# Second chunk's residual added by VectorE, and one-source comparisons for the narrow chunk, in the expert stage of an image network

## The edit

The second chunk of every expert (`k % GR == 1`) is added by VectorE, as the last expert's three chunks already were, and GpSimd only sends it; the semaphore counts follow. The narrow chunk's three comparisons, which took their second factor from a broadcast column in memory, become the same operations with constants that the wide chunks use; the column and its three writes go.

```diff
+BY_POOL = [k for k in range(TB1) if k % GR != 1]
...
-    eps = sb("eps", [P, 6])
+    eps = sb("eps", [P, 3])
...
+    def dve_adds(turn, k):
+        return k % GR == 1 or (isinstance(turn, int) and turn == E // 2 - 1 and k >= GR)
...
-                    if not last or k < GR:
+                    if not dve_adds(E // 2 - 1 if last else j, k):
                         pool.wait_ge(z_ok, TB1 * j + k + 1)
                         if not first or k >= 2:
                             pool.wait_ge(out_ok[p], j * (16 * SENT[p]) + 16 * sent[p])
                         nc.gpsimd.tensor_tensor(zo[:, p, 0:w], z2[:, p, 0:w], rB[q][:, k0:k0 + w, 0:C],
                                                 ALU.add).then_inc(zo_ok, 1)
-                        pool.wait_ge(zo_ok, TB1 * j + k + 1)
+                        pool.wait_ge(zo_ok, 4 * j + BY_POOL.index(k) + 1)
                     else:
-                        pool.wait_ge(added_ok, k - GR + 1)
+                        pool.wait_ge(added_ok, 2 * j + 1 + (k - GR + 1 if last and k >= GR else k // GR))
...
-            def z2_free(n):
-                if isinstance(n, int) and n == GR * E - 1:
-                    dve.wait_ge(added_ok, 1)
-                else:
-                    dve.wait_ge(zo_ok, n - 1)
-
-            def bound(i, w):
-                return eps[:, 3 + i:4 + i].unsqueeze(2).to_broadcast([P, w, C])
-
-            def add_rest(n, k):
+            def z2_free(turn, k):
+                back = (turn, k - 2) if k >= 2 else (turn - 1, k - 2 + TB1)
+                if not dve_adds(*back):
+                    dve.wait_ge(zo_ok, 4 * back[0] + BY_POOL.index(back[1]) + 1)
+
+            def add_rest(n, turn, k):
                 q, k0, w, p = k // GR, k % GR * TPB, WIDTH[k % GR] // P, k % 2
                 dve.wait_ge(z_ok, n + 1)
-                dve.wait_ge(out_ok[p], (E // 2 - 1) * (16 * SENT[p]) + 16 * sum(WIDTH[m % GR] // P for m in range(p, k, 2)))
+                if since(turn, 1) or k >= 2:
+                    dve.wait_ge(out_ok[p], turn * (16 * SENT[p]) + 16 * sum(WIDTH[m % GR] // P for m in range(p, k, 2)))
                 tt(zo[:, p, 0:w], z2[:, p, 0:w], rB[q][:, k0:k0 + w, 0:C], ALU.add).then_inc(added_ok, 1)
...
-                elif step == 1 and w < TPB:
-                    dve.wait_ge(z1_ok, n + 1)
-                    stt(z4[:, 0:w], a, 0.0, bound(0, w), ALU.is_lt, ALU.mult)
-                    stt(z3[:, 0:w], a, 0.0, bound(2, w), ALU.mult, ALU.is_equal)
-                    if not first:
-                        z2_free(n)
-                    stt(z2[:, p, 0:w], a, 0.0, bound(1, w), ALU.is_gt, ALU.mult).then_inc(zs_ok, 1)
                 elif step == 1:
...
-                        guard(step, TB1 * j + k - back, j if k >= back else j - 1, (k - back) % TB1, first and k - back < 2)
-                        if last and step == 3 and k - back >= GR:
-                            add_rest(TB1 * j + k - back, k - back)
+                        turn, kk = j if k >= back else j - 1, (k - back) % TB1
+                        guard(step, TB1 * j + k - back, turn, kk, first and k - back < 2)
+                        if step == 3 and dve_adds(turn, kk):
+                            add_rest(TB1 * j + k - back, turn, kk)
```

More of the change, by code:

```diff
@@ L1063, in constants @@
                 nc.vector.memset(carry[:], 0.0).then_inc(slot_ok, 1)
-                for i, v in enumerate((-BIG, BIG, 0.0)):
-                    nc.vector.memset(eps[:, 3 + i:4 + i], v)
                 ch(nc.vector.memset(scanm[:], 1.0))
@@ L1560, in guard @@
                     if not first:
-                        z2_free(n)
+                        z2_free(turn, k)
                     ts(z2[:, p, 0:w], a, 0.0, BIG, ALU.is_gt, ALU.mult).then_inc(zs_ok, 1)
@@ L1598, in _ @@
                 guard(step, GR * E - 2, E // 2 - 1, TB1 - 2, False)
-            add_rest(GR * E - 2, TB1 - 2)
+            add_rest(GR * E - 2, E // 2 - 1, TB1 - 2)
             for step in range(4):
                 guard(step, GR * E - 1, E // 2 - 1, TB1 - 1, False)
-            add_rest(GR * E - 1, TB1 - 1)
+            add_rest(GR * E - 1, E // 2 - 1, TB1 - 1)
         @block.tensor
```

## The program it belongs to

```python
def _L1_ffn_ref(h, gate_w, gate_b, w1, b1, w2, b2):
    # T = 8192 tokens, D = 128, F = 512, E = 8 experts, C = ceil(1.25 * T / E) = 1280 slots each
    x = h.reshape(T, D)
    probs = softmax(x @ gate_w + gate_b)
    idx = argmax(probs); prb = probs[idx]
    pos = place of the token in its expert;  kept = pos < C
    buf[idx, pos] = x                                   # dropped where not kept
    hmid = relu(einsum('ecd,edf->ecf', buf, w1) + b1)
    ybuf = einsum('ecf,efd->ecd', hmid, w2) + b2
    y = ybuf[idx, min(pos, C - 1)] * (prb * kept)
    return nan_to_num(y, nan=0.0, posinf=10000.0, neginf=-10000.0)

t = t + _L1_ffn_ref(_ln_t(t), ...)                      # the residual
```

## The kernel as it stood

| | before |
|---|---|
| median of three runs, us | 784.46 (783.95 to 787.5) |
| the profiled execution, us | 781.65 |
| its span, us | 779.8 |
| mean granted TensorE clock | 0.854 |
| TensorE busy, whole span | 72% |
| VectorE busy, whole span | 73% |
| ScalarE busy, whole span | 67% |
| GpSimd busy, whole span | 62% |
| TensorE, VectorE, ScalarE, GpSimd busy from 680 to 700 us, of 20 us | 17.95, 17.59, 15.11, 14.72 us |
| granted clock from 680 to 700 us | 1.00 |
| indirect transfers of the rows out (L750) | 80, mean 1072 ns on GpSimd |
| GpSimd's residual add (L743), 128x512 and 128x256 | 14 and 7, mean 1226 and 734 ns |
| narrow chunk's first comparison (L1551) | 8, mean 1645 ns |

### One profiled run, no edit

The page is one execution under the profiler, slowest core; times in us unless marked ns, Lnnn a source line. Parts: engine busy times, 40 slices in busy tenths (PEclk is TensorE's granted clock), DMA queues, the critical chain, the costliest instruction groups (busy, mean ns, idle before and its releaser), DMA issues.

```text
span 779.8 us, 12151 instructions
## 1 busy us (share of the span) xinstructions
PE 563.3 (72%) x2809; PEld 449.9 (58%) x2809; DVE 567.5 (73%) x1711; ACT 524.0 (67%) x931; POOL 483.2 (62%) x501
## 2 busy tenths in 40 slices
PE   0369945535469999999977988838803988888880
PEld 0257735524347777788755767726702777677760
DVE  4766448999958767777984899938730788888892
ACT  7967536746468888999974776727621877777760
POOL 5521212777777772177777776777772177777774
PEclk9999975555579999999997999877955999999995
DMA  9966899957159999999953575527835134454410
GB/s 209 199 141 168 207 257 315 326 122 249 55 183 303 367 361 358 286 316 329 314 193 88 158 263 170 173 99 228 273 106 160 35 111 131 152 151 149 140 35 13
DMA packets 123606, 153.90 MB, mean 197 GB/s; under 512 B 16356, under 2 KB 91467, under 8 KB 122400
## 3 DMA queue, kind: packets, MB, share of 16 engines
q1 hardware_dynamic: 109536, 125.44, 54.6%
q0 software_dynamic: 13824, 27.87, 11.1%
q10 hardware_dynamic: 192, 0.02, 0.0%
HBM read 80.42 MB, written 70.42 MB: 193 GB/s over the span
## 4 chain that ended last, share of the span: by engine, by line
PE 24%; POOL 24%; issue 19%; DVE 11%; SPq 8%; DMA 6%; ACT 5%; POOLq 1%; DVEq 0%; ACTq 0%
POOL rows_back L699 9%; PE banks L1609 7%; POOL l_rows_scratch L686 6%; PE banks L1611 6%; PE banks L1610 5%; PE banks L1615 5%; POOL slots_scratch L715 5%; SPq L425 4%; POOL out_x L750 3%; DMA tile_rows<-l_rows_scratch 3%; DMA slots_scratch<-rows_out,slot 2%; DMA edge_lo<-x_lo 1%; ACT x_norm L798 1%; DVE l_z_neg L1551 1%; DVE l_hidden_lo L1520 1%
## 5 line engine op out<-in xcount | busy, mean ns | idle before, releaser
L699 POOL DMA_INDIRECT rows_back<-l_y_scratch,y_rows_of_tokens x128 | 139.1, 1087 | 71.7 <-issue 43.3
L686 POOL DMA_INDIRECT l_rows_scratch<-rows,slots x128 | 129.2, 1009 | 62.1 <-issue 62.1
L750 POOL DMA_INDIRECT out_x<-l_out,rows_rest x80 | 85.7, 1072 | 28.2 <-issue 28.0
L868 ACT ACTIVATE hidden<-banks,tile_w 128x512 f32<-128x512 f32 x92 | 63.2, 688 | 20.9 <-PE banks L1611 12.6
L715 POOL DMA_INDIRECT slots_scratch<-rows_out,slot x64 | 63.6, 994 | 19.5 <-issue 18.9
L1752 PE MATMUL banks<-image_hi,conv_w_sign 128*128 128x512 f32 x144 | 68.0, 472 | 1.5 <-DVE image_lo L1410 1.5
L1752 PE MATMUL banks<-image_lo,conv_w_sign 128*128 128x512 f32 x144 | 66.4, 461 | 0.0
L1314 DVE TENSOR_TENSOR tile_x_lo<-banks,tile_x_hi 128x512 fp32r<-128x512 f32 x46 | 31.8, 691 | 44.5 <-ACT tile_x_hi L859 44.3
L1028 ACT ACTIVATE l_hidden<-banks,l_biases 128x512 f32<-128x512 f32 (+1 forms) x96 | 59.7, 622 | 5.5 <-PE banks L1611 5.0
L1520 DVE TENSOR_TENSOR l_hidden_lo<-l_hidden,l_hidden_hi 128x512 fp32r<-128x512 f32 (+1 forms) x96 | 57.5, 599 | 6.3 <-ACT l_hidden_hi L1010 6.2
L1337 DVE TENSOR_TENSOR hidden_lo<-hidden,hidden_hi 128x512 fp32r<-128x512 f32 x92 | 59.7, 690 | 0.0
(11 more groups left out here) (278 smaller groups left out, 1806.8 us busy)
## 6 DMA issues: line engine op xcount, KB each, us to landing
tile_w<-l_weights_scratch SPq DMA_DIRECT2D x46, 518.0 KB, 5.2
tile_rows<-l_rows_scratch SPq DMA_DIRECT2D x46, 272.0 KB, 5.0
l_y_scratch<-y_rows SPq DMA_DIRECT2D x46, 256.0 KB, 5.3
slots_scratch<-empty_row SPq DMA_DIRECT2D x8, 1290.0 KB, 15.5
l_weights_scratch<-l_w_split SPq DMA_DIRECT2D x16, 512.0 KB, 4.6
l_w_parts<-l_weights_scratch SPq DMA_DIRECT2D x8, 1024.0 KB, 6.6
conv_w_raw<-in_L_conv_weight SPq DMA_DIRECT2D x4, 1152.0 KB, 16.4
rows_norm<-slots_scratch SPq DMA_DIRECT2D x7, 640.0 KB, 4.5
```

The costliest lines, as they stand in the source:

```text
L686: nc.gpsimd.indirect_dma_start(out=xs, out_offset=bass.IndirectOffsetOnAxis(ap=pos[:, k, b, g:g + 1], axis=0), in_=rowb[:, b, g, :], in_of ...
L699: nc.gpsimd.indirect_dma_start(out=back[:, b % HALF, k, g, :], out_offset=None, in_=ys[0:(h + 1) * TH * N, :], in_offset=bass.IndirectOffs ...
L750: nc.gpsimd.indirect_dma_start(out=out_rows, out_offset=bass.IndirectOffsetOnAxis(ap=rB[q][:, k0 + t, C + 1:C + 2].bitcast(U32), axis=0), ...
L868: nc.scalar.activation(hb[:, 2 * q + f, :], ps[:, 2 * q + f, :], ACT.Gelu, bias=part(W[r][:, 2 * F0 + f:2 * F0 + f + 1])).then_inc(gelu_ok, 1)
```

## Forecast, written ahead of the run

The prediction took TensorE, fed by VectorE, to bound the last stage. Seven stalls at 1.0 us each (7.0 us) plus about 0.5 us in the tail gave 784.5 - 7.5 = 777.0 us, range 773.5 to 781.0 us.

## Measured

Change in run time: -0.92%.

| | before | after |
|---|---|---|
| median, us | 785.88 (20 runs) | 778.48 (20 runs) |
| ratio to before, 95% interval | | 0.9908 (0.9892 to 0.9924) |
| span of the profiled execution, us | 779.8 | 777.8 |
| VectorE busy, us | 567.5 | 561.3 |
| GpSimd busy, us | 483.2 | 475.9 |

The change makes the kernel 7.4 us faster by the medians, 0.92% by the ratio. The two profiled executions are only 2.0 us apart, because the earlier stages, which the change doesn't touch, took 4.6 us longer in the second one: the transposes that open the expert stage began at 596.73 us before and at 601.33 us after. From there to the end it is 183.1 us before and 176.5 us after, 6.6 us less. So stages are compared by their own length here, not by the time at which they end.

The account below looks back on a forecast made before the run.

Parts of the forecast that it names:

- The main cause: Last stage: GpSimd's 1.22 us second-chunk add and VectorE's narrow-chunk first comparison get in each other's way, 1.74 against 0.42 us.
- both halves of the change act on the stall: Narrow chunk on VectorE: moved add and one-source comparisons, estimated 0.25 us each, together save VectorE 1.1 us per expert.
- the add is put where TensorE isn't waiting: Second chunk's add on VectorE, 0.6 to 0.7 us: placed so that nearly all of TensorE's 1.14 us idle time goes.
- TensorE's stall was worth at most its 1.14 us: TensorE idles 1.13 to 1.14 us per expert before a hidden block's low part; nearly all of it should go.
- The 1.0 us per expert: Gain taken from TensorE's 1.14 us idle time per expert; seven such stalls to the last expert, 7.0 us.
- The tail: End of the kernel, set by GpSimd's row transfers: about 0.5 us comes off as GpSimd loses the add.
- The rival with the late output buffer: VectorE's add waits for its buffer from GpSimd's transfers, TensorE stalls as before, near 784 us; within 0.5% given 0.11.
- TensorE's full clock: Last stage, about 602 to 760 us: TensorE runs at full clock and has the least slack.

## Looking back

### Why the prediction was nearly right in size, and which steps missed

**The main cause is the one that was forecast.** Before the change, GpSimd's 1.2 us add of each expert's second chunk ran at the same time as VectorE's first comparison of the narrow chunk, and held it: 1.74 to 1.86 us in seven experts, against 0.42 us in the one where GpSimd had nothing to add. VectorE works in order, so the low part behind the comparison came late and TensorE stood still for 1.11 to 1.16 us in every one of these experts. Taking that add away from GpSimd ends it. With the add moved to VectorE and the comparisons left as they were, the comparison took 0.41 to 0.44 us, and the kernel 0.9907 of the time before (0.9873 to 0.9940), 778.43 us; the whole change takes 0.9908 (0.9892 to 0.9924), 778.48 us. With the shorter comparisons alone it took 0.9988 (0.9966 to 1.0011), which isn't distinguishable from no change.

**That both halves of the change act on the stall: wrong.** The prediction read the collision rightly but credited the one-source form with part of the cure. A one-source comparison meeting GpSimd's add was held too: 1.62 to 1.73 us where it takes 0.28 us by itself. The Trainium skill, "SBUF — State Buffer", section "Who interferes with whom", says that a VectorE operation with two inputs in SBUF contends with a GpSimd operation that reads SBUF, that one in a two-port mode, which `tensor_scalar` can enter, contends with GpSimd too, and that one of the two then blocks fully. That both forms were held, and until 0.17 us (one source) or 0.29 us (two) after GpSimd's add ended, agrees with that.

**That the add is put where TensorE isn't waiting: wrong by 0.44 us per expert.** The prediction looked at TensorE's matmul waits in the kernel before and found none at that place. A place without a wait can still be without slack. With the add there, the low part behind it comes late and TensorE's weight load waits 0.31 to 0.44 us for it, once per expert. With this add left out on both engines an expert takes 18.37 us, with the add on VectorE 18.81 us.

**That TensorE's stall was worth at most its 1.14 us: wrong the other way.** Without collision and without the add an expert is 1.40 us shorter than before (19.77 to 18.37 us). That is as much as the comparison was held for (1.32 to 1.44 us over its 0.42 us); TensorE's weight loads stood idle 1.28 to 1.33 us there, more than the idle time between the matmuls from which the forecast took its 1.14 us.

**The 1.0 us per expert: 0.77 us was measured.** The account goes by the five experts from GpSimd's add for the second expert to that for the seventh, in one trace of each kernel. Removing the collision at no cost takes an expert from 19.77 us to 18.37 us, 1.40 us less. The add on VectorE gives back 0.44 us (18.81 us). The shorter comparisons, which by themselves gained 0.25 us (19.52 us), give back 0.19 us on top of the moved add (19.00 us), because they shift the two engines against each other: GpSimd's remaining add, that of the narrow chunk, now meets a low part of VectorE, 1.17 us for 0.69 us, and TensorE waits 0.91 us behind it where it waited 0.44 us. With that narrow add left out of the changed kernel the low part took 0.69 us, the wait was 0.44 us again, and an expert 18.58 us. The prediction had no term for the adds that stay with GpSimd. That 1.0 us lies near 0.77 us is in part luck: two costs it didn't have, 0.44 and 0.19 us, against a gain that it took 0.40 us too small.

**The tail: 0.5 us was forecast beside the seventh expert's 1.0 us, 1.5 us in all; 1.9 us was measured.** From GpSimd's add for the seventh expert to the end it was 40.7 us and is 38.8 us. In this stretch the chain of work that ended last lies on GpSimd alone, before and after, so the add that it no longer does counts directly: the first transfer of the seventh expert's second chunk starts 9.23 us after the add for its first chunk before, and 7.77 us after it now, 1.46 us of the 1.9. This is the term that came out larger, and it made up for part of what the period lacked: the sum by the traces is 6 x 0.77 + 1.9 = 6.5 us, that of the forecast 7.5 us. The medians differ by 7.4 us (6.0 to 8.5 us by the interval of the ratio). That this is so near 7.5 us is luck, as the terms missed in both directions. Of the 1.5 us between the forecast time and the measured one, 1.4 us are the starting point, 784.46 us by three runs and 785.88 us by twenty.

**The rival with the late output buffer: didn't happen.** VectorE's add needs its buffer back from GpSimd's transfers; had these landed late, VectorE would have stalled in front of TensorE as before. In the changed kernel's stretch around 690 us it starts at 687.23 us, 0.13 us behind the end of the copy in front of it (686.34 us, 0.76 us). Over all its ten instances the trace after has one wait for a transfer, 0.6 us, in the last expert, where the kernel before had one of 1.2 us.

**TensorE's full clock** was read rightly where it counts: the granted clock is 1.00 (2.4 GHz) from 640 to 740 us before and after. From 758 us on it is 0.50 (1.2 GHz) in both, where the chain that ends last runs on GpSimd. So no part of the gain is a change of clock.

### What to carry to other kernels

When one operation takes four times what its equals take, look at what the other engines do in that same stretch before blaming its form: here the rows of the two engines overlapped in seven experts, and the one expert without the overlap had the short time. Moving work off the engine that collides costs its place on the other: ask of that place not only whether the critical engine waits there, in matmuls and weight loads both, but how much slack it has. And a faster operation shifts two free-running engines against each other, so check what the remaining colliding work will meet; the parts of a change need not add up.

### What the runs showed of the hardware

Not every overlap with GpSimd's add costs something. The add of each expert's first chunk runs over VectorE's scaling of a result. In the kernel before this one lies beside GpSimd's add of 699.69 us, which took 1.19 us:

```profile
700.17 0.69 DVE L1547 TENSOR_TENSOR l_z<-banks,rows_rest 128x512 f32<-128x512 f32 x1 [0.35 <-PE banks L1615]
```

Both keep their time, in all experts of all six kernels: 0.68 to 0.69 us for the scaling, 1.18 to 1.28 us for the add. This operation takes one operand from TensorE's banks; the ones that were held take theirs from SBUF. No run varied that alone.

Which of the two is held doesn't follow from the recorded starts. With the shorter comparisons alone, the comparison of 694.04 us, started 0.26 us before GpSimd's add of 694.30 us, was held until 0.17 us after that add's end, and the add kept its 1.21 us. With the add moved alone, the low part of 694.42 us with GpSimd's narrow add 0.05 us behind it kept its 0.69 us, and the add was stretched to 1.18 us from 0.7 us. With the whole change, the low part of 694.59 us with the narrow add 0.55 us behind it was stretched to 1.17 us, and so was the add, to 1.15 us. The other experts repeat this. The comparisons start 0.22 to 0.34 us ahead of the 128x512 add, and end 0.16 to 0.29 us behind it. The low parts start 0.04 to 0.67 us ahead of the 128x256 add, and each of the 16 that do so, in three kernels, ends 0.53 to 0.54 us before that add ends, however early it started. The section "Who interferes with whom" of the Trainium skill's "SBUF — State Buffer" says that the operation which starts first keeps the pair; by the recorded starts only the second of the three cases above goes that way. Either the record of a start isn't the moment at which the ports are taken, or there is more to it; no run here tells which.
